# One-column dummy activations on ScalarE ahead of exponentials and gelus, in an attention and feed-forward block on one core

### What does this kernel compute?

```python
def attn(x, w_lhs, w_rhs):
    scores = jnp.einsum('nsd,ntd->nst', x * w_lhs, x * w_rhs)
    return jnp.einsum('nst,ntd->nsd', jax.nn.softmax(scores, axis=2), x)

def ffn(x, w1_w, w1_s, w2_w, w2_s, h1_w, h1_s, h2_w, h2_s, w3_w, w3_s):
    def _tlin(x, w, s):
        return jnp.einsum('bsi,oi->bso', x, w) * s
    h = jax.nn.silu(_tlin(x, w1_w, w1_s)) * _tlin(x, w2_w, w2_s)   # 128 -> 512
    h = jax.nn.gelu(_tlin(h, h1_w, h1_s), approximate=False)       # 512 -> 512
    h = jax.nn.gelu(_tlin(h, h2_w, h2_s), approximate=False)       # 512 -> 512
    return _tlin(h, w3_w, w3_s)                                    # 512 -> 128

x = x + layernorm(attn(layernorm(x), w_lhs, w_rhs))
x = x + layernorm(ffn(layernorm(x), ...))
```

### What was edited?

`load_table(func)` runs an activation of one column into a column of `table_loader` that belongs to the function. It is called at 20 places of the list ahead of an exponential or a gelu, 3 of them in the loop of 8 passes, so it runs 41 times there; each call stands before the wait of the activation behind it. The silu dummy goes through the same helper and reads `ones` in place of `columns`.

```diff
@@ -47,7 +47,7 @@
 
         ident = sb("ident", [P, P], f32)
         ones = sb("ones", [P, P], f32)
-        table_loader = sb("table_loader", [P, 1], f32)
+        table_loader = sb("table_loader", [P, 3], f32)
         minus_half = sb("minus_half", [P, T], f32)
         columns = sb("columns", [P, 4 * K + 3], f32)
         neg_wlr = sb("neg_wlr", [P, 1], f32)
@@ -1124,6 +1124,10 @@
 
         @block.scalar
         def _(act):
+            def load_table(func):
+                col = (ACT.Exp, ACT.Silu, ACT.Gelu).index(func)
+                nc.scalar.activation(table_loader[:, col:col + 1], ones[:, 0:1], func)
+
             def high_xT(b):
                 act.wait_ge(xT_turned, b + 1)
                 wait_free(act, scores_done, T, b, 0)
@@ -1160,8 +1164,7 @@
 
             def silu(b, m):
                 if m == 0:
-
-                    nc.scalar.activation(table_loader[:, :], columns[:, 0:1], ACT.Silu)
+                    load_table(ACT.Silu)
                 act.wait_ge(gated_mm, b * K + m + 1)
                 wait_free(act, gated_done, K, b, m - 1)
                 nc.scalar.activation(gate[:, m % 2, :], hid_bank[2 * (m % 2)][:, :], ACT.Silu,
@@ -1202,7 +1205,7 @@
                                      accum_out=lo_sum[:, c:c + 1]).then_inc(lo_summed, 1)
 
             act.wait_ge(consts_ready, 2)
-            nc.scalar.activation(table_loader[:, :], ones[:, 0:1], ACT.Exp)
+            load_table(ACT.Exp)
             act.wait_ge(columns_loaded, 16)
             def start():
                 sum_lo(0)
@@ -1258,12 +1262,15 @@
                 high_e(2, 3)
                 high_xT(3)
                 high_aT(3)
+                load_table(ACT.Gelu)
                 gelu1(0, 0)
                 gelu1(0, 1)
                 gelu1(0, 2)
                 gelu1(0, 3)
+                load_table(ACT.Exp)
                 softmax(3, 0)
                 softmax(3, 1)
+                load_table(ACT.Gelu)
                 gelu2(0, 0)
                 high_e(3, 0)
                 gelu2(0, 1)
```

### What did one profiled run look like?

One profiled execution on the slowest core, in us unless ns is written; L12 is line 12 of the kernel. 1 busy time (PEld: TensorE's weight loads), 2 busy tenths in 40 slices (PEclk: granted clock), 3 DMA queues, 4 the chain that ended last, 5 costly groups with the idle time before them and its releaser, 6 DMA issues.

```text
span 506.4 us, 9435 instructions
## 1 busy us (share of the span) xinstructions
PE 486.3 (96%) x2850; PEld 387.8 (77%) x2850; DVE 394.4 (78%) x1178; ACT 447.9 (88%) x750; POOL 228.8 (45%) x249
## 2 busy tenths in 40 slices
PE   7889999999999999999999999999999999999993
PEld 6677778787887878778787878778787887787771
DVE  5999889696968969696896969789695778666564
ACT  5989898999989899998989998999998999886862
POOL 3366744545254454525445452433626234133620
PEclk9989999999999999999999999999999999999997
DMA  7122010111203020110303011010220101100112
GB/s 272 42 85 62 2 62 2 51 55 39 65 0 104 0 69 34 41 63 0 104 0 97 7 41 62 1 62 3 63 83 1 62 3 63 42 1 1 41 64 65
DMA packets 12989, 24.23 MB, mean 48 GB/s; under 512 B 1568, under 2 KB 2080, under 8 KB 12960
## 3 DMA queue, kind: packets, MB, share of 16 engines
q1 hardware_dynamic: 12960, 23.87, 14.6%
HBM read 15.48 MB, written 8.39 MB: 47 GB/s over the span
## 4 chain that ended last, share of the span: by engine, by line
PE 70%; ACT 13%; DVE 11%; issue 4%; DMA 1%; POOL 0%; POOLq 0%; DVEq 0%; ACTq 0%
PE hid_bank L350 19%; PE hid_bank L352 18%; PE score_bank L299 4%; ACT hC_full L1174 3%; PE hid_bank L371 3%; PE score_bank L318 3%; PE mix_bank L340 2%; PE hid_bank L375 2%; PE mix_bank L336 2%; PE hid_bank L376 2%; PE hid_bank L372 2%; PE w_bank L308 2%; PE mix_bank L337 2%; PE w_bank L352 2%; PE score_bank L321 2%
## 5 line engine op out<-in xcount | busy, mean ns | idle before, releaser
L350 PE MATMUL hid_bank<-hA_hi,w_hi 128*128 128x512 f32 x256 | 106.5, 416 | 0.2 <-DVE hA_full L1513 0.2
L350 PE MATMUL hid_bank<-hB_hi,w_hi 128*128 128x512 f32 x256 | 104.0, 406 | 1.3 <-DVE hB_lo L1606 1.2
L352 PE MATMUL hid_bank<-hB_lo,w_hi 128*128 128x512 f32 x256 | 101.4, 396 | 0.1
L352 PE MATMUL hid_bank<-hA_lo,w_hi 128*128 128x512 f32 x256 | 101.1, 395 | 0.0
L2067 POOL TENSOR_TENSOR hC_lo<-hC_full,hC_hi 128x512 fp32r<-128x512 f32 x60 | 76.4, 1293 | 30.0 <-ACT hC_full L1174 29.9
L1513 DVE SCALAR_TENSOR_TENSOR hA_full<-hid_bank,columns,gate 128x512 f32<-128x512 f32 x64 | 46.6, 746 | 24.6 <-ACT gate L1167 24.6
L1598 DVE TENSOR_TENSOR eT_lo<-score_bank,eT_hi 128x512 f16<-128x512 f32 x56 | 38.0, 679 | 31.7 <-ACT eT_hi L1148 31.7
L350 PEld LDWEIGHTS hid_bank<-hB_hi,w_hi 128*128 128x128 f32 x256 | 48.2, 188 | 13.0 <-DVE hB_lo L1606 3.3
L352 PEld LDWEIGHTS hid_bank<-hB_lo,w_hi 128*128 128x128 f32 x256 | 48.3, 189 | 10.7 <-DVE hB_lo L1606 1.2
L350 PEld LDWEIGHTS hid_bank<-hA_hi,w_hi 128*128 128x128 f32 x256 | 48.3, 189 | 9.5 <-DVE hA_full L1513 1.1
L352 PEld LDWEIGHTS hid_bank<-hA_lo,w_hi 128*128 128x128 f32 x256 | 48.4, 189 | 8.4
(11 more groups left out here) (111 smaller groups left out, 1229.7 us busy)
## 6 DMA issues: line engine op xcount, KB each, us to landing
x_res<-x_dram SPq DMA_DIRECT2D x16, 256.0 KB, 2.7
out_dram<-x SPq DMA_DIRECT2D x16, 256.0 KB, 2.0
x_tail<-out_dram SPq DMA_DIRECT2D x16, 256.0 KB, 2.9
x_in<-x_dram SPq DMA_DIRECT2D x15, 256.0 KB, 2.8
out_dram<-y_out SPq DMA_DIRECT2D x15, 256.0 KB, 3.0
w_raw<-weights_dram SPq DMA_DIRECT2D x5, 512.0 KB, 5.3
x_ahead<-x_dram SPq DMA_DIRECT2D x1, 256.0 KB, 4.5
w_raw<-weights_dram SPq DMA_DIRECT2D x1, 256.0 KB, 5.8
```

The source lines that it names most:

```text
L350: nc.tensor.matmul(bank[:, :], w_hi[:, w], hi, start=first, stop=False)
L352: mm = nc.tensor.matmul(bank[:, :], w_hi[:, w], lo, start=False, stop=last and not general)
```

### How fast was the old version?

| | |
|---|---|
| time, median of 3 (lowest to highest) | 508.02 us (507.04 to 508.20) |
| the profiled execution | 508.16 us |
| its span | 506.4 us |
| TensorE matmuls busy | 486.3 us (96%) |
| ScalarE busy | 447.9 us (88%) |
| VectorE busy | 394.4 us (78%) |
| GpSimd busy | 228.8 us (45%) |
| mean granted TensorE clock | 0.991 |
| chain that ended last, by engine | PE 70%, ACT 13%, DVE 11%, issue 4% |
| the dummy ahead of silu (L1164), 16 times | activation 203 ns, table load 1283 ns |

### What was predicted before the run?

The prediction took TensorE to carry the chain of waits nearly all the time between first and last batches. Its terms, 1.9 + 0.3 + 2.0 - 0.3 = 3.9 us, led from 508.0 to 504.1 us, range 501.8 to 506.4 us.

### Did it help?

Change in run time: -1.4%.

The kernel after the change takes 500.86 us (499.69 to 501.75), the kernel before in the same comparison 508.11 us (507.04 to 508.95): ratio 0.9858, 95% interval [0.9832, 0.9884], so 7.25 us less. The profiled execution's span went from 506.4 to 499.7 us.

The account below looks back on a forecast made before the run.

Parts of the forecast that it names:

- TensorE bounds the kernel: Whole kernel: TensorE carries nearly all the chain between first and last batches; a 1.283 us load counts only where TensorE waits.
- The loop: Third score tile's first matmul, 0.47 us against 0.23 us, loses 0.24 us in 8 passes: 1.9 us; gating-product wait about 0.3 us.
- the second term: In the loop, a matmul that waits for the gating product may give about 0.3 us more over the loop.
- The finish: Last batches: TensorE idles 0.24, 0.61, 0.62, 0.36 us behind gelu results; stalls together 2.5 us, 2.0 us taken as recovered.
- Dummies cost 0.3 us in the first batches: First batches, where ScalarE and VectorE carry the chain: new one-column activations of 0.2 us may cost 0.3 us.
- The way to the other side: VectorE's queue ends the stalls, nothing gained; a fifth of 8.2 us of dummies on the path: 509.7 us; chance of slower 0.04.

### Why the direction and the mechanism were right and the size was too small

The main cause: 57 table loads of 1.283 us for exponentials and gelus stood behind the semaphore waits of their activations, and ScalarE idled 29.3 us in all just ahead of them. The change moves 41 of them: a one-column activation ahead of the wait lets the load run in that time, and most of the stalls of TensorE behind them go. This gave 7.25 us, 508.11 to 500.86 us. With the same dummies in the same places but as copies that need no table the kernel took 508.44 us against 508.43 us, so it is the place of the load that counts. Dummies in the loop alone gave 505.19 us (3.05 us less), dummies in the finish alone, the steps behind the loop, 503.42 us (4.82 us less).

The forecast was 504.1 us, 3.9 us less, with a range from 501.8 to 506.4 us; 500.86 us lies below it. Point by point:

- **TensorE bounds the kernel, and a load counts only where TensorE ends up waiting for it: right.** Ahead of all 75 loads ScalarE idled 30.3 us before and 2.0 us after, and for 28.3 us less of that the kernel gained 7.25 us.
- **The loop, 1.9 us from a score tile's first matmul and about 0.3 us from a matmul that waits for a gating product: mechanism right, the second term too small.** That first matmul fell from 0.47 to 0.24 us in the chain, 0.23 us in each of 8 passes, nearly as forecast. The second place, in the chain before `275.32 0.34 PE hid_bank L371`, is a gated matmul that starts 0.04 us behind the end of VectorE's gating product. It had 0.11 us of stall in each pass, and that went too: 0.9 us where 0.3 us was put down. The traces show 0.35 us a pass, 2.8 us against 2.2 us.
- **The finish, 2.0 us from four stalls in the last batches: the step that failed.** It measured 5.0 us, some 4.8 us of it from the dummies. The main reason is that places were left out. The forecast went by the idle time that the timeline marks, but a matmul's record lasts 0.40 us while steady matmuls start 0.23 us apart, so that a stall behind such matmuls is shown 0.17 us too short and a short one not at all. The forecast added 0.17 us to each of its four stalls, but looked for no others. At 322.42, 335.49 and 487.62 us nothing is marked, and 0.44, 0.23 and 0.45 us were gained there. These and other places, among them 365.5 us with 0.28 us marked as idle, gave 2.2 us that the forecast left out. The four stalls that it counted were put at 2.5 us and gave 2.6 us. From the 2.5 us half a microsecond was taken off, since another producer might end the waits soon after. That was right for one of the four, at 391.8 us, where 0.62 of 0.78 us went; at the other three the stall went whole, and the matmul behind it, which the forecast hadn't counted, came 0.1 us earlier as well. That the four came out near their full sum is in part luck.
- **Dummies cost 0.3 us in the first batches: too high, they cost about 0.05 us there.** From the first gated matmul at 34.9 us, ahead of the first new dummy, to that at 68.4 us the distance to the kernel before went from 0.81 to 0.86 us only. One place in the finish, a matmul near 426.6 us, lost 0.15 us, but a matmul at 424.1 us had just gained 0.14 us, so the two together cost nothing. It isn't shown that a dummy did this: with copies as dummies in the same places nothing was lost there. The matmul follows two operations of VectorE, and the longer one, a low half, took 1.83 us in place of 1.69 us; why it did stays open.
- **The way to the other side, that VectorE's queue and not the table loads ends the stalls, so that nothing is gained:** it held for none of the stalls counted. With the finish's dummies alone the idle 0.62 and 0.36 us that ended with VectorE's low half went. VectorE makes the low halves from ScalarE's results, so where VectorE was the releaser its wait was ScalarE's load handed on.

So the misses add up: 0.6 us in the loop, 3.0 us in the finish and 0.25 us for the dummies, on a forecast of 3.9 us, make 7.8 us by the traces, where the medians give 7.25 us.

Which load of a pass pays was tried for two of the three. With the exponentials' dummy alone in the loop the kernel took 508.63 us against 508.24 us: ScalarE's idle time only moved to the next load, from 0.38 to 1.19 us, since that one still stood behind the wait for layer 2's first result. With the second gelu layer's dummy alone it took 506.46 us, 0.29 of the 0.35 us of each pass. The idle time ahead of a load (1.53 us at the exponentials, 0.38 us at the gelus) says how far the load can move, not what that is worth.

The Trainium skill, in "ScalarE: Activation LUTs", section "What ACT_TABLE_LOAD costs", gives 1283 ns for the load and about 1380 ns more for a drain, about 2.66 us for a switch. The load agrees (1283 ns in all of them). The second part doesn't show here: a load that began at 262.10 us was followed by its activation at 263.40 us. Another, for silus, began at 272.25 us, 0.02 us behind the end of the gelu ahead of it, and was followed at 273.54 us. So a switch cost ScalarE 1.30 us, and the measurement decides.

### What carries over to other kernels?

Where an activation needs another table and ScalarE idles ahead of it, a one-column activation of the new function ahead of the wait hides up to the load's 1.28 us for 0.1 to 0.2 us of the engine's time. What that is worth is read at the consumer: follow the wait of the bounding engine back to the last load before it, since an earlier load ahead of an earlier wait alone gave nothing here. Count the bounding engine's stalls from the starts of its matmuls, up to the matmul behind the stall; over-long pieces of the chain only say where to look. The idle time that the timeline marked in the finish was 2.1 us where some 4.8 us were gained.

### What did the runs show of the hardware beyond that?

TensorE's granted clock dips early in some executions, ahead of the first of the new dummies at about 42 us, and not always at the same place. Windows of 5 us from 25 us on (engine by engine busy, then the granted clock, DMA share, GB/s), kernel before:

```profile
25.00:30.00 5.00, 4.10 (x26) 3.34 (x25) 4.86 (x14) 3.75 (x9) 3.97 (x3) 0.66 0.35 83
30.00:35.00 5.00, 4.18 (x52) 3.65 (x51) 4.75 (x20) 4.59 (x11) 2.22 (x3) 1.00 0.35 128
```

kernel after:

```profile
25.00:30.00 5.00, 3.70 (x26) 2.89 (x26) 5.00 (x15) 4.17 (x10) 4.12 (x3) 0.79 0.31 92
30.00:35.00 5.00, 4.87 (x52) 4.25 (x50) 4.03 (x16) 3.64 (x10) 1.42 (x3) 0.87 0.35 120
```

with the loop's dummies alone (the window behind it has 1.00 as well):

```profile
25.00:30.00 5.00, 3.69 (x40) 3.01 (x38) 5.00 (x15) 4.38 (x11) 4.08 (x3) 1.00 0.32 99
```

In the dip 512-column matmuls start 0.43 us apart in place of 0.23 us, which is the lower of the two levels, 1.2 in place of 2.4 GHz. In the trace after, three of them in a row ran so, in the trace before one and part of the next. The trace after came out of it 0.8 us behind the one before; in the trace without a dip the matmuls were 0.7 us ahead of the one before. TensorE had stood idle for 0.92 and some 0.73 us shortly before, with the same releasers in all three traces, so this alone doesn't decide. Of the seven traces five have the dip and two have none. Why it comes earlier, later or not at all these runs don't tell. It makes single traces differ by up to 1.5 us in their first 35 us, where these kernels do the same work, so a small gain is better read from the distance between matmuls of a loop than from a span.
